# Two row gathers in flight at most, with a wait ahead of each, and the groups written out

## The chip, the cores and the metric

One core of a Trainium2 chip runs the kernel. The metric is the device time of one execution in microseconds (us), the median of several runs. Before the change it is 7219.45 us (three runs, 7197.32 to 7219.56).

## The reference, cut to what matters

The input is x, 32 images of 64 channels and 48 x 48 pixels. A convolution-like stage computes, for each image, the squared positive cosine similarity of all its 2304 pixels and applies it to a projection. Then all 73,728 pixels are nodes of a graph with 262,144 random edges and one self loop per node, 335,872 edges in all. The part that the change touches is the graph attention:

```python
h = (x_flat @ W_gat).reshape(M, HEADS, NUM_EXPERTS)
a_src = (h * att_src).sum(-1)
a_dst = (h * att_dst).sum(-1)
e = jax.nn.leaky_relu(a_src[src] + a_dst[dst], negative_slope=0.2)
e_max = jax.ops.segment_max(e, dst, num_segments=M)
ee = jnp.exp(e - e_max[dst])
denom = jax.ops.segment_sum(ee, dst, num_segments=M)
alpha = ee / (denom[dst] + 1e-16)
msg = h[src] * alpha[:, :, None]
agg = jax.ops.segment_sum(msg, dst, num_segments=M)
```

The node sums go through a layer norm and a top-2 gate, which weighs four small expert networks per pixel; their result is added to x.

## The kernel before, in words

The kernel has two parts. `sort_edges` (L79 to L564) sorts the edges by destination with DVE and TensorE and writes to DRAM, in sorted order, the index of each edge's source row (`gidx`), its destination (`dstd`) and a mark where a new destination begins (`stf`). It also works out, for each of the 8 groups of edges, how many images must be finished before the group's source rows exist (`need`).

`flow` (L567 on) runs the five engines side by side. The image stage, on PE, ACT and DVE, takes the 32 images one after another; for each it writes 2304 rows of 24 numbers (16 values of h, 4 source and 4 destination scores, 96 bytes a row) into the table `htab` in DRAM (SP, L921). SP runs this stage's transfers only, until it is over.

POOL (L1045 to L1143) gathers the rows of the sorted edges. The 335,872 edges are 8 groups (G) of 4 chunks (KCH); a chunk is 82 columns (CW) of 128 edges. One indirect DMA (L1078) fetches 128 rows of `htab`, one for each partition, 12 KB in all, by the indices in one column of `cidx`. That makes 8 x 4 x 82 = 2624 gathers. The chunks alternate between two buffers of `rows`. For a group, POOL waits for the images that it needs (L1089), copies the indices of the group's first edges (`heads`) to `chead`, gathers their rows to `cadh` (L1094) and later copies these to `adh` for DVE (L1108). For a chunk it waits until the buffer's last store has landed (L1099), copies the indices to `cidx` (L1101), issues 10 gathers (EARLY), stores the chunk before to DRAM in one transfer of 984 KB (`raw_d`, L1084), and issues the other 72 gathers. Gathers do not wait for one another: each adds 16 to the semaphore of its buffer, `rows_in[c % 2]`, and only the store waits, for all 82 of its chunk (L1082). Group 0 is written out in the program; groups 1 to 7 are a loop of POOL (L1117), which is why the indices are copied to fixed places.

When the image stage is over, SP loads the stored chunks to `got` (L976), DVE runs the segmented scans on each (L1680 to L1700), and SP stores the result to `seg_d` (L981). After the last chunk, the ends of segments that cross partitions are mended (L1719 to L1745, with 8 gathers to `fix`, L1124, and 8 scatters, L1129). In the last stage POOL gathers one row per pixel from `seg_d` (L1142, 576 gathers to `R`), and DVE, ACT and PE compute the gates and the experts.

Of the kernel before, what the change touches and what calls it, by code (L numbers as in the profile page):

```python
# [16 lines left out]
I32 = mybir.dt.int32  # L17
# [5 lines left out]
P = 128  # L23
# [543 lines left out]
def flow(nc, n, Wc, bc, Wg, att_s, att_d, b_gat, gamma, beta, W1, b1, W2, b2):  # L567
    B, C, NP, HE, NH, NX = n.B, n.C, n.NP, n.HE, n.NH, n.NX
    RW = n.ROW
# [17 lines left out]
    G, W, CW = n.G, n.W, n.CW  # L587
    KCH = W // CW
    NK = G * KCH
    EARLY = 10  # L590
    TW = QT
    EW = 384
    ECH = HALF // EW
# [7 lines left out]
    with ExitStack() as ctx, ExitStack() as early, ExitStack() as late:  # L601
        def sb(name, shape, dt=F32):
            return ctx.enter_context(nc.sbuf_tensor(name, shape, dt))

        def sem(name):
            return ctx.enter_context(nc.semaphore(name))
# [10 lines left out]
        idx = sb("idx", [P, G, W], I32)  # L617
        cidx = sb("cidx", [P, 2, CW], I32)
        heads = sb("heads", [P, G], I32)
        chead = sb("chead", [P, 1], I32)  # L620
        cadh = sb("cadh", [P, RW])
        adh = sb("adh", [P, G, RW])
        pos = sb("pos", [P, NT], I32)
        nidx = sb("nidx", [P, 2, TW], I32)
# [103 lines left out]
        g = ph("ge", [GROWS, 2, NP], F16)  # L728
# [66 lines left out]
        ad_in = sem("ad_in")  # L795
        ad_rdy = sem("ad_rdy")
        ci_rdy = sem("ci_rdy")
        passed = sem("passed")
        sp_passed = sem("sp_passed")
        rows_in = [sem("rows_in0"), sem("rows_in1")]  # L800
        raw_out = [sem("raw_out0"), sem("raw_out1")]
        img_done = sem("img_done")
        ew_in = sem("ew_in")
# [240 lines left out]
        @block.gpsimd  # L1044
        def _(pool):  # L1045
            pool.memset(mean[:, :], 1.0 / C).then_inc(pc, 1)  # L1046
            pool.wait_ge(pc, 1)
            pool.tensor_tensor(centre[:, :], n.ident[0:C, 0:C], mean[:, :], ALU.subtract).then_inc(const_ready, 1)
            pool.tensor_copy(ident16[:, :], n.ident[:, :]).then_inc(const_ready, 1)
            pool.memset(epsc[:, 0:1], 1e-6).then_inc(const_ready, 1)  # L1050
            pool.memset(epsc[:, 1:2], 1e-5).then_inc(const_ready, 1)
            pool.iota(offi[:, :], pattern=[[1, W]], base=0, channel_multiplier=0).then_inc(c_rdy, 1)
            pool.iota(gi[:, :], pattern=[[1, G]], base=0, channel_multiplier=0).then_inc(c_rdy, 1)
            pool.iota(pi[:, :], pattern=[[1, 1]], base=0, channel_multiplier=W).then_inc(c_rdy, 1)
            pool.memset(fix[:, :, :], 0.0).then_inc(f_rdy, 1)
            pool.memset(lows[:, :, :], 0.0)
            pool.memset(highs[:, :, :], 0.0).then_inc(m_rdy, 1)
            pool.memset(epsg[:, :], 1e-5)
            pool.wait_ge(m_rdy, 1)
            for i in range(NX - 1):  # L1060
                pool.memset(lows[:, i + 1, 0:i + 1], 1.0)
                pool.memset(highs[:, i, i + 1:NX], 1.0).then_inc(m_rdy, 1)
            pool.memset(pickf[:, :, :], 0.0).then_inc(pk, 1)
            for k in range(2):
                pool.wait_ge(pk, k + 1)
                pool.affine_select(out=pickf[:, :, :], in_=pickf[:, :, :], compare_op=ALU.not_equal, fill=1.0 / GSPLIT,
                                   base=-k * NX, pattern=[[-1, NX], [0, HID]], channel_multiplier=1).then_inc(pk, 1)
            pool.wait_ge(pk, 3)
            pool.tensor_copy(pick[:, :, :], pickf[:, :, :]).then_inc(pk, 1)
            pool.wait_ge(p_in, 16)  # L1070
            pool.tensor_scalar(pos[:, :], pos[:, :], -1.0, None, ALU.add).then_inc(m_rdy, 1)
            pool.wait_ge(h_in, 16)
            pool.wait_ge(i_in, 16)
            pool.wait_ge(f_rdy, 1)

            def gather(g, c, j0, j1):
                for j in range(j0, j1):
                    pool.indirect_dma_start(out=rows[:, c % 2, j, :], out_offset=None, in_=n.htab,  # L1078
                                            in_offset=bass.IndirectOffsetOnAxis(ap=cidx[:, c % 2, j:j + 1], axis=0)).then_inc(rows_in[c % 2], 16)

            def store_raw(g, c, nth):
                pool.wait_ge(rows_in[c % 2], nth * 16 * CW)  # L1082
                pool.sem_inc(passed, 1)
                pool.dma_start(chunk_of(rawv, g, c), rows[:, c % 2, :, :].rearrange("p j c -> p (j c)")).then_inc(raw_out[c % 2], 16)  # L1084

            def group(g, before):
                one = (lambda t: t[:, bass.ds(g, 1)]) if before else (lambda t: t[:, g:g + 1])
                need = pool.value_load(one(n.need), min_val=16, max_val=16 * B)
                pool.wait_ge(o_hx, need)  # L1089
                pool.sem_inc(passed, 1)  # L1090
                pool.tensor_copy(chead[:, :], one(heads)).then_inc(ci_rdy, 1)  # L1091
                pool.wait_ge(ci_rdy, g * (KCH + 1) + 1)
                pool.sem_inc(passed, 1)
                pool.indirect_dma_start(out=cadh[:, :], out_offset=None, in_=n.htab,  # L1094
                                        in_offset=bass.IndirectOffsetOnAxis(ap=chead[:, 0:1], axis=0)).then_inc(ad_in, 16)
                for c in range(KCH):
                    nth = g * (KCH // 2) + c // 2
                    if before or c >= 2:
                        pool.wait_ge(raw_out[c % 2], nth * 16)  # L1099
                        pool.sem_inc(passed, 1)  # L1100
                    pool.tensor_copy(cidx[:, c % 2, :], one(idx)[:, :, c * CW:(c + 1) * CW].rearrange("p a j -> p (a j)")).then_inc(ci_rdy, 1)  # L1101
                    pool.wait_ge(ci_rdy, g * (KCH + 1) + c + 2)
                    pool.sem_inc(passed, 1)
                    gather(g, c, 0, EARLY)
                    if c == 0:
                        pool.wait_ge(ad_in, 16 * (g + 1))
                        pool.sem_inc(passed, 1)
                        pool.tensor_copy(one(adh).rearrange("p a c -> p (a c)"), cadh[:, :]).then_inc(ad_rdy, 1)  # L1108
                        pool.wait_ge(ad_rdy, g + 1)
                        pool.sem_inc(passed, 1)  # L1110
                    if c:
                        store_raw(g, c - 1, g * (KCH // 2) + (c - 1) // 2 + 1)
                    elif before:
                        store_raw(g - 1, KCH - 1, g * (KCH // 2))
                    gather(g, c, EARLY, CW)
            group(0, False)
            with pool.Fori(1, G) as gg:  # L1117
                group(gg, True)
            store_raw(G - 1, KCH - 1, NK // 2)
            pool.wait_ge(v_fi, 1)  # L1120
            for par in range(2):
                pool.wait_ge(seg_out[par], 16 * (NK // 2))
            for k in range(G):
                pool.indirect_dma_start(out=fix[:, k, :], out_offset=None, in_=n.seg,  # L1124
                                        in_offset=bass.IndirectOffsetOnAxis(ap=fi[:, 0, k:k + 1], axis=0),
                                        bounds_check=E + M - 1, oob_is_err=False).then_inc(fix_in, 16)
            pool.wait_ge(v_fixo, 1)
            for k in range(G):
                pool.indirect_dma_start(out=n.seg, out_offset=bass.IndirectOffsetOnAxis(ap=fi[:, 1, k:k + 1], axis=0),  # L1129
                                        in_=fixo[:, k, :], in_offset=None,  # L1130
                                        bounds_check=E + M - 1, oob_is_err=False).then_inc(fix_out, 16)
            pool.wait_ge(fix_out, 16 * G)
            with pool.Fori(0, B // 2) as it:
                for par in range(2):
                    k = it * 2 + par
                    pool.wait_ge(r_free, k + 1)
                    pool.sem_inc(passed, 1)
                    pool.tensor_copy(nidx[:, par, :], pos[:, bass.ds(k * TW, TW)]).then_inc(n_rdy, 1)
                    pool.wait_ge(n_rdy, k + 1)
                    pool.sem_inc(passed, 1)  # L1140
                    for j in range(TW):
                        pool.indirect_dma_start(out=R[:, par, j, :], out_offset=None, in_=n.seg,  # L1142
                                                in_offset=bass.IndirectOffsetOnAxis(ap=nidx[:, par, j:j + 1], axis=0)).then_inc(r_in[par], 16)  # L1143
# [717 lines left out]
```

## Time and profile before

| | |
|---|---|
| median of three runs | 7219.45 us (7197.32 to 7219.56) |
| the profiled execution | 7196.91 us |
| its span, first to last instruction | 7195.2 us |
| mean granted TensorE clock | 0.797 of full speed |
| busy: PE | 3909.4 us (54%) |
| busy: DVE | 4180.2 us (58%) |
| busy: ACT | 2868.8 us (40%) |
| busy: POOL | 3653.2 us (51%) |
| L1078, the row gathers: count, busy | 2624, 2959.4 us |

The stages in the span are: the sort up to about 1270 us, the image stage from 1378 to 4341 us, the rest of the gathers and the scans to about 6020 us, and the gates and experts to the end. POOL waits for 1271.4 us until `flow` begins and for 791.9 us more until the first group's images are there. A busy share is an average over stages with different limits; what a change in one stage is worth must be read in that stage. For POOL, an indirect DMA is "busy" while its descriptors are made; the time until the data has landed is not part of it.

### The profile page before, as it was taken

Reading aid. Unit: us, or ns where it says so; the run is one execution under the profiler, and the core shown is the slowest. Engines: PE = TensorE matmul, PEld = TensorE weight load, DVE = VectorE, ACT = ScalarE, POOL = GpSimd, SP = SyncE. Lnnn points to the kernel's source line nnn. Section 1 sums busy time; section 2 is a strip of 40 time slices with the busy share of each in tenths; the row PEclk is TensorE's granted clock in tenths of the full one; section 3 lists DMA queues with packets and bytes.
Section 4 is the critical chain, followed back from the end, with each engine's and each line's share of the span. In section 5 each row is a group of like instructions: output and inputs, shape, how many; then the busy total and the mean of one; then the engine's idle time right before and its main releaser. Section 6 shows DMA issues by size and latency. Waiting matters only on the chain.

```text
span 7195.2 us, 67664 instructions
## 1 busy us (share of the span) xinstructions
PE 3909.4 (54%) x19408; PEld 1318.5 (18%) x19408; DVE 4180.2 (58%) x4795; ACT 2868.8 (40%) x3766; POOL 3653.2 (51%) x3461
## 2 busy tenths in 40 slices
PE   0011110499999999999999991000000001888888
PEld 0011110133333333333333330000000000222222
DVE  8999999555555555555555557941111112766666
ACT  0010001577777777777777772100000000454444
POOL 3000000000007777777777778887777775654542
PEclk9965555699999999999999995555555555998889
DMA  1000000011112222222122223321111111222222
GB/s 51 0 0 0 0 0 22 21 30 30 30 27 43 43 50 44 46 41 50 41 49 44 49 44 113 125 60 43 26 45 43 28 43 43 62 60 60 63 62 56
DMA packets 287271, 303.58 MB, mean 42 GB/s; under 512 B 178302, under 2 KB 242025, under 8 KB 286185
## 3 DMA queue, kind: packets, MB, share of 16 engines
q1 hardware_dynamic: 145848, 226.51, 10.3%
q0 software_dynamic: 107840, 72.05, 6.8%
q10 hardware_dynamic: 33280, 1.18, 0.2%
q8 instruction: 167, 2.74, 0.2%
q14 instruction: 136, 1.11, 0.0%
HBM read 139.76 MB, written 140.87 MB: 39 GB/s over the span
## 4 chain that ended last, share of the span: by engine, by line
POOL 42%; PE 15%; issue 15%; DVE 6%; ACT 3%; DMA 0%; DVEq 0%; POOLq 0%; SPq 0%; ACTq 0%
POOL rows L1078 41%; PE acc L1218 4%; PE up L1310 2%; PE gram L1237 2%; PE eacc L1298 2%; PE gram L1238 2%; PE gb L1318 1%; DVE hg L1832 1%; ACT hid L1473 1%; ACT L1473 1%; ACT rel L1405 0%; DVE res L1822 0%; PE misc L1165 0%; PE misc L1192 0%; DVE xs L1788 0%
## 5 line engine op out<-in xcount | busy, mean ns | idle before, releaser
L1078 POOL DMA_INDIRECT rows<-htab_d,cidx x2624 | 2959.4, 1128 | 816.7 <-issue 789.8
L1593 DVE TENSOR_TENSOR s<-rel 128x1024 f32<-128x1024 f32 (+1 forms) x960 | 1071.1, 1118 | 1334.6 <-ACT rel L1405 1329.6
L1405 ACT ACTIVATE rel<-gram 128x1024 f32<-128x1024 f32 (+1 forms) x1440 | 1344.2, 940 | 724.1 <-PE gram L1238 681.4
L1218 PE MATMUL acc<-s,gT 128*64 128x512 f32 (+1 forms) x5760 | 1435.1, 577 | 0.0
L1237 PE MATMUL gram<-hl 128*128 128x512 f16 (+1 forms) x2880 | 1034.0, 364 | 88.7 <-ACT rel L1405 51.0
L1238 PE MATMUL gram<-hl,lh 128*128 128x512 f16 (+1 forms) x2880 | 1020.3, 360 | 0.0
L1274 PE MATMUL tailsT<-ident,tails 128*20 128x128 f32 x24 | 4.4, 364 | 1657.2 <-DVE tails L1719 1657.2
L1442 ACT ACTIVATE FX<-X 128x656 f32<-128x656 f32 x32 | 24.0, 749 | 1583.8 <-DVE X L1689 1583.8
L1142 POOL DMA_INDIRECT R<-seg_d,nidx x576 | 550.4, 956 | 192.3 <-issue 165.3
L241 PE MATMUL turned<-ident,edges 128*128 128x128 f32 x544 | 99.1, 363 | 1007.0 <-DVEq L358 1007.0
L1046 POOL MEMSET mean<- 64x64 f32 x1 | 0.1, 145 | 1271.4 <-POOLq L90 1271.4
L1680 DVE TENSOR_TENSOR A<-got,stg 128x328 f32<-128x328 f32 x32 | 30.3, 946 | 1049.8 <-DMA got<-raw_d 1049.7
L1832 DVE TENSOR_TENSOR hg<-gb,hid 128x768 f32<-128x768 f32 x384 | 367.5, 957 | 339.4 <-ACT hid L1473 280.9
L1473 ACT ACTIVATE hid<-up,b1t 128x768 f32<-128x768 f32 x384 | 345.7, 901 | 538.5 <-PE up L1310 536.1
L1410 ACT ACTIVATE s<-rel 128x1024 f32<-128x1024 f32 (+1 forms) x480 | 466.4, 972 | 20.1
L1237 PEld LDWEIGHTS gram<-hl 128*128 128x128 f16 x2880 | 281.4, 98 | 1050.8 <-issue 721.7
L259 ACT ACTIVATE edges<-turned 128x1024 f32<-128x1024 f32 x68 | 67.7, 1023 | 934.6 <-PE turned L241 934.5
L308 DVE TENSOR_TENSOR edges<-edges 128x2048 f32<-128x2048 f32 (+1 forms) x204 | 412.0, 2019 | 33.8 <-ACT edges L259 26.5
L309 DVE TENSOR_TENSOR edges<-edges 128x2048 f32<-128x2048 f32 (+1 forms) x204 | 410.5, 2012 | 0.0
L1091 POOL COPY chead<-heads 128x1 int32 (+1 forms) x8 | 2.7, 334 | 791.9 <-DMA htab_d<-hx 791.9
L1310 PE MATMUL up<-tne,w 64*128 64x384 f32 x1536 | 400.5, 602 | 0.6 <-DVEq L1733 0.6
L1218 PEld LDWEIGHTS acc<-s,gT 128*64 128x64 f32 x5760 | 285.7, 135 | 552.4 <-issue 518.4
(333 smaller groups left out, 4659.9 us busy)
## 6 DMA issues: line engine op xcount, KB each, us to landing
rows<-htab_d,cidx POOLq DMA_INDIRECT x2624
raw_d<-rows POOLq DMA_DIRECT2D x32, 984.0 KB, 4.1
got<-raw_d SPq DMA_DIRECT2D x32, 984.0 KB, 5.2
seg_d<-got SPq DMA_DIRECT2D x32, 984.0 KB, 3.9
lh<-hl SPq DMA_DIRECT2D x64, 288.0 KB, 4.0
x_d<-x SPq DMA_DIRECT2D x32, 576.0 KB, 2.7
tn_d<-tf SPq DMA_DIRECT2D x32, 576.0 KB, 2.8
tne<-tn_d SPq DMA_DIRECT2D x32, 576.0 KB
```

The source lines that it names most:

```text
L308: dve.tensor_tensor(lo, a, b, ALU.min)
L1078: pool.indirect_dma_start(out=rows[:, c % 2, j, :], out_offset=None, in_=n.htab, in_offset=bass.IndirectOffsetOnAxis(ap=cidx[:, c % 2, j:j ...
L1142: pool.indirect_dma_start(out=R[:, par, j, :], out_offset=None, in_=n.seg, in_offset=bass.IndirectOffsetOnAxis(ap=nidx[:, par, j:j + 1], a ...
L1218: last = pe.matmul(acc[(par + c) % 2][j * C:(j + 1) * C, 0:w], gT[:, par, 2 * k + j, :], s2[:, u % SLOTS, j * w:(j + 1) * w], start=k == 0 ...
L1237: pe.matmul(bank[:, j, 0:w], hl[:, par, pixels], hl[:, par, o:o + w], start=True, stop=False)
L1238: last = pe.matmul(bank[:, j, 0:w], lh[:, par, pixels], hl[:, par, o:o + w], start=False, stop=True)
L1310: last = pe.matmul(up[i % 2][:, h, 0:EW], w1[rows_, k, :], tne[rows_, par, cp * EW:(cp + 1) * EW], start=True, stop=True)
L1405: act.activation(rel[:, t % RELS, 0:2 * w].rearrange("p (j x) -> p j x", j=2), gram[(par + t) % 2][:, :, 0:w], ACT.Relu, scale=1.0 / SPLIT ...
L1410: act.activation(s2[:, t % SLOTS, 0:2 * w], rel[:, t % RELS, 0:2 * w], ACT.Square).then_inc(a_s2, 1)
L1473: act.activation(hid[:, i % 2, :, :], up[i % 2][:, :, 0:EW], ACT.Gelu, bias=b1t[:, i % NX:i % NX + 1]).then_inc(a_hid, 1)
L1593: dve.tensor_tensor(s2[:, t % SLOTS, 0:2 * w], rel[:, t % RELS, 0:2 * w], rel[:, t % RELS, 0:2 * w], ALU.mult).then_inc(v_s2, 1)
L1832: dve.tensor_tensor(hg[:, i % 2, :, :], gb[:, :, 0:EW], hid[:, i % 2, :, :], ALU.mult).then_inc(v_hg, 1)
```

## The change

Each gather waits until the gather before the last has landed. The gathers are counted through the whole program (t); gather t adds 16 to `landed[t % 2]` and, from the third on, waits first until that semaphore stands at 16 x (t // 2). The store of a chunk waits on both semaphores for the counts of all gathers up to the chunk's end. All eight groups are written out, without a loop. The head rows are gathered from `heads` straight to `adh`, without the copies through `chead` and `cadh`, and `ad_rdy` is raised by a plain increment. The increments of `passed` in this part go.

```diff
--- before.py
+++ after.py
@@ -588,6 +588,7 @@
     KCH = W // CW
     NK = G * KCH
     EARLY = 10
+    IN_FLIGHT = 2
     TW = QT
     EW = 384
     ECH = HALF // EW
@@ -617,8 +618,6 @@
         idx = sb("idx", [P, G, W], I32)
         cidx = sb("cidx", [P, 2, CW], I32)
         heads = sb("heads", [P, G], I32)
-        chead = sb("chead", [P, 1], I32)
-        cadh = sb("cadh", [P, RW])
         adh = sb("adh", [P, G, RW])
         pos = sb("pos", [P, NT], I32)
         nidx = sb("nidx", [P, 2, TW], I32)
@@ -797,7 +796,7 @@
         ci_rdy = sem("ci_rdy")
         passed = sem("passed")
         sp_passed = sem("sp_passed")
-        rows_in = [sem("rows_in0"), sem("rows_in1")]
+        landed = [sem(f"landed{f}") for f in range(IN_FLIGHT)]
         raw_out = [sem("raw_out0"), sem("raw_out1")]
         img_done = sem("img_done")
         ew_in = sem("ew_in")
@@ -1075,48 +1074,40 @@
 
             def gather(g, c, j0, j1):
                 for j in range(j0, j1):
+                    t = (g * KCH + c) * CW + j
+                    if t >= IN_FLIGHT:
+                        pool.wait_ge(landed[t % IN_FLIGHT], 16 * (t // IN_FLIGHT))
                     pool.indirect_dma_start(out=rows[:, c % 2, j, :], out_offset=None, in_=n.htab,
-                                            in_offset=bass.IndirectOffsetOnAxis(ap=cidx[:, c % 2, j:j + 1], axis=0)).then_inc(rows_in[c % 2], 16)
-
-            def store_raw(g, c, nth):
-                pool.wait_ge(rows_in[c % 2], nth * 16 * CW)
-                pool.sem_inc(passed, 1)
+                                            in_offset=bass.IndirectOffsetOnAxis(ap=cidx[:, c % 2, j:j + 1], axis=0)).then_inc(landed[t % IN_FLIGHT], 16)
+
+            def store_raw(g, c):
+                end = (g * KCH + c + 1) * CW
+                for f in range(IN_FLIGHT):
+                    pool.wait_ge(landed[f], 16 * ((end - f + IN_FLIGHT - 1) // IN_FLIGHT))
                 pool.dma_start(chunk_of(rawv, g, c), rows[:, c % 2, :, :].rearrange("p j c -> p (j c)")).then_inc(raw_out[c % 2], 16)
 
-            def group(g, before):
-                one = (lambda t: t[:, bass.ds(g, 1)]) if before else (lambda t: t[:, g:g + 1])
-                need = pool.value_load(one(n.need), min_val=16, max_val=16 * B)
+            def group(g):
+                need = pool.value_load(n.need[0:1, g:g + 1], min_val=16, max_val=16 * B)
                 pool.wait_ge(o_hx, need)
                 pool.sem_inc(passed, 1)
-                pool.tensor_copy(chead[:, :], one(heads)).then_inc(ci_rdy, 1)
-                pool.wait_ge(ci_rdy, g * (KCH + 1) + 1)
-                pool.sem_inc(passed, 1)
-                pool.indirect_dma_start(out=cadh[:, :], out_offset=None, in_=n.htab,
-                                        in_offset=bass.IndirectOffsetOnAxis(ap=chead[:, 0:1], axis=0)).then_inc(ad_in, 16)
+                pool.indirect_dma_start(out=adh[:, g, :], out_offset=None, in_=n.htab,
+                                        in_offset=bass.IndirectOffsetOnAxis(ap=heads[:, g:g + 1], axis=0)).then_inc(ad_in, 16)
                 for c in range(KCH):
-                    nth = g * (KCH // 2) + c // 2
-                    if before or c >= 2:
-                        pool.wait_ge(raw_out[c % 2], nth * 16)
-                        pool.sem_inc(passed, 1)
-                    pool.tensor_copy(cidx[:, c % 2, :], one(idx)[:, :, c * CW:(c + 1) * CW].rearrange("p a j -> p (a j)")).then_inc(ci_rdy, 1)
-                    pool.wait_ge(ci_rdy, g * (KCH + 1) + c + 2)
-                    pool.sem_inc(passed, 1)
+                    k = g * KCH + c
+                    if k >= 2:
+                        pool.wait_ge(raw_out[c % 2], (g * (KCH // 2) + c // 2) * 16)
+                    pool.tensor_copy(cidx[:, c % 2, :], idx[:, g, c * CW:(c + 1) * CW]).then_inc(ci_rdy, 1)
+                    pool.wait_ge(ci_rdy, k + 1)
                     gather(g, c, 0, EARLY)
                     if c == 0:
                         pool.wait_ge(ad_in, 16 * (g + 1))
-                        pool.sem_inc(passed, 1)
-                        pool.tensor_copy(one(adh).rearrange("p a c -> p (a c)"), cadh[:, :]).then_inc(ad_rdy, 1)
-                        pool.wait_ge(ad_rdy, g + 1)
-                        pool.sem_inc(passed, 1)
-                    if c:
-                        store_raw(g, c - 1, g * (KCH // 2) + (c - 1) // 2 + 1)
-                    elif before:
-                        store_raw(g - 1, KCH - 1, g * (KCH // 2))
+                        pool.sem_inc(ad_rdy, 1)
+                    if k:
+                        store_raw((k - 1) // KCH, (k - 1) % KCH)
                     gather(g, c, EARLY, CW)
-            group(0, False)
-            with pool.Fori(1, G) as gg:
-                group(gg, True)
-            store_raw(G - 1, KCH - 1, NK // 2)
+            for k in range(G):
+                group(k)
+            store_raw(G - 1, KCH - 1)
             pool.wait_ge(v_fi, 1)
             for par in range(2):
                 pool.wait_ge(seg_out[par], 16 * (NK // 2))
```

## Rows read from the trace of the kernel before

**Rows 1.** The page: the chain that ended last, by line.

```profile
POOL rows L1078 41%; PE acc L1218 4%; PE up L1310 2%; PE gram L1237 2%; PE eacc L1298 2%; PE gram L1238 2%; PE gb L1318 1%; DVE hg L1832 1%; ACT hid L1473 1%; ACT L1473 1%; ACT rel L1405 0%; DVE res L1822 0%; PE misc L1165 0%; PE misc L1192 0%; DVE xs L1788 0%
```

**Rows 2.** The waits of POOL: who waits for whom, us in total, times, longest us.

```profile
POOL rows L1078 <- issue: 789.8, 2591, 0.3
...
POOL rows L1078 <- POOL cidx L1101: 26.1, 32, 0.8
...
POOL cadh L1094 <- POOL chead L1091: 7.0, 8, 1.0
POOL raw_d L1084 <- POOL adh L1108: 6.7, 7, 1.0
```

**Rows 3.** L1078 alone in stretches: us, POOL busy (gathers), clock, DMA share, GB/s.

```profile
2300.00:2800.00 500.00, 386.17 (x345) 0.99 0.21 46
...
5100.00:5300.00 200.00, 152.06 (x146) 0.50 0.18 41
```

**Rows 4.** Timeline, 5010 to 5022 us: start, us, what, idle before.

```profile
5010.48 0.95 DVE L1680 TENSOR_TENSOR A<-got,stg 128x328 f32<-128x328 f32 x1 [92.87 <-DMA got<-raw_d]
...
5021.88 3.62 DVE L1697 TENSOR_TENSOR_SCAN S<-G 128x1660 f32<-128x1660 f32 x1
5022.02 5.43 POOL L1078 DMA_INDIRECT rows<-htab_d,cidx  x1 [0.30 <-issue]
```

**Rows 5.** L1078 as a whole: busy us, mean ns, idle before; then min/median/max, first and last start.

```profile
L1078 POOL DMA_INDIRECT rows<-htab_d,cidx x2624 | 2959.4, 1128 | 816.7 <-issue 789.8
...
L1078 POOL DMA_INDIRECT rows<-htab_d,cidx x2624: 941/947/5437, 2157.5 to 5990.4; - x188
```

**Rows 6.** The chain that ended last, 5990 to 6083 us: start, us, what.

```profile
5990.12 0.30 issue
5990.43 2.32 DMA rows<-htab_d,cidx
...
6080.48 2.40 DMA R<-seg_d,nidx
```

**Rows 7.** The chain at the first cidx, before its first gather.

```profile
2156.69 0.77 issue
```

**Rows 8.** Groups of POOL: busy us, mean ns, idle before by releaser.

```profile
L212 POOL TENSOR_TENSOR signfold<-signfold 128x32 f32<-128x32 f32 (+5 forms) x48 | 30.2, 629 | 3.8
...
L1091 POOL COPY chead<-heads 128x1 int32 (+1 forms) x8 | 2.7, 334 | 791.9 <-DMA htab_d<-hx 791.9
```

**Rows 9.** Timeline of POOL at 2235 us, in group 0.

```profile
2235.19 1.77 POOL L1078 DMA_INDIRECT rows<-htab_d,cidx  x1 [0.30 <-issue]
```

**Rows 10.** DMA issues: count, KB each, median us to landing.

```profile
raw_d<-rows POOLq DMA_DIRECT2D x32, 984.0 KB, 4.1
got<-raw_d SPq DMA_DIRECT2D x32, 984.0 KB, 5.2
seg_d<-got SPq DMA_DIRECT2D x32, 984.0 KB, 3.9
lh<-hl SPq DMA_DIRECT2D x64, 288.0 KB, 4.0
x_d<-x SPq DMA_DIRECT2D x32, 576.0 KB, 2.7
...
xh<-in_x SPq DMA_DIRECT2D x66, 256.0 KB, 4.1
...
htab_d<-hx SPq DMA_DIRECT2D x32, 216.0 KB, 3.5
```

**Rows 11.** PE's matmuls of the image stage: ns min/median/max, first and last start.

```profile
L1237 PE MATMUL gram<-hl x2880: 272/379/634, 1377.8 to 4340.6; 128*128 128x512 f16 x160, 128*128 128x256 f16 x32
```

**Rows 12.** Times to landing of L1094 (heads), L1124 (fix) and L1129 (scatter).

```profile
DMA to landing us min/median/max: 2.2/2.5/3.5
...
DMA to landing us min/median/max: 2.4/2.7/4.9
...
DMA to landing us min/median/max: 2.1/2.1/2.2
```

## The prediction

> **What bounds the kernel now.** The profiled execution spans 7195.2 us and took 7196.91 us on the device; the median of the three runs is 7219.45 us, 22.5 us more. I make the sum against the profiled one and add 22.5 at the end. I call a difference under 0.3% (22 us) no change; that is about what a measurement of this kernel can tell.
>
> I read the page first, then the waits of POOL, then stretches of L1078. On the page the chain of work that ended last lies on POOL's row gathers for 41% of the span [rows 1]. The table of waits shows 789.8 us of idle time ahead of L1078 put down to issue, 2591 times at most 0.3 us, and nothing of its gathers that waits for images; the one long wait for these, 791.9 us, stands ahead of the very first copy of heads (L1091) [rows 2, 8]. The gathers start at 2157.5 us and the last at 5990.4 [rows 5]. So this is a train of 2624 gathers in 3833 us, 1.46 us apiece. Image work ends inside it: L1078 runs 345 gathers in 500 us beside the images and 146 in 200 us near the end [rows 3]. DVE in that last part sits idle 92.87 us before a chunk arrives [rows 4], so it follows POOL. What is behind the last gather is a fixed tail of some 1200 us: a microsecond more per gather train is a microsecond more in the end. Nothing covers it.
>
> An undisturbed gather takes 0.95 us (median 947 ns) and the next one starts 0.30 us later: a period of 1.25 us [rows 5, 6]. The mean is 1128 ns, so 2624 x 0.181 = 475 us are lost in gathers held up beside DVE work; the longest, 5.43 us, lies over a DVE scan of 3.62 us [rows 4, 5].
>
> **What a wait for the gather before last costs.** Now gather t may start only when t-2 has landed. The last gather of the train starts at 5990.43 and lands 2.32 us later; the last one of an R tile takes 2.40 [rows 6]. I take 2.36 from start to landing. Two periods of today are 2.50 us, so already 1.9 gathers are in flight, and the limit of two sits right at the present pace. What decides is the restart, from landing to the next start, of which the trace has no case with a wait on an indirect DMA itself. Bounds: below, the 0.30 us that stand ahead of every gather, wait or not [rows 6]. Above, 0.77 us of issue (idle 0.81 in the table) between a satisfied wait and the first gather behind it, as after the copy of cidx [rows 2, 7]; there the wait is an instruction of its own and POOL's queue is empty. A compute instruction of POOL that waits for its forerunner loses 3.8 us in 48, or 0.08 us [rows 8]. I take 0.30 + 0.08 = 0.38 us: the new wait stands on the gather itself, which can be decoded while it waits.
>
> The Trainium skill (Perfetto Trace Analysis, DMA Instruction — SWDGE) draws the semaphore wait behind decode and push; by it the small restart is right, no run shown here tests it.
>
> **Term A, the wait in a quiet train.** Period (2.36 + 0.38) / 2 = 1.37 instead of 1.25 us: 0.12 x 2624 = 315 us. A held-up gather gives the one before it time to land, so the next wait is free: 475 us at about 0.8 each (durations of 1.77 stand beside 0.95 [rows 9]) are some 590 gathers, 590 x 0.12 = 71 us back. A is 245 us. With the restart at 0.30 it is 0.08 x 2624 - 47 = 163; at 0.81 it is 0.335 x 2624 - 198 = 681.
>
> The Trainium skill (DMA: Bandwidth & Descriptors, Anatomy of one DMA) fits a DMA from this queue with 2.0 us plus bytes / 436e3. For the 12 KB of one gather that gives 2.03 us, a loop of (2.03 + 0.38) / 2 = 1.2 us under today's 1.25, and the change would cost nothing. The trace's 2.32 and 2.40 speak against it; the result it would give is rival 3, worked out there from rows.
>
> **Term B, late landings.** Today a gather that lands late costs nothing, as only the chunk's end waits. With two in flight POOL stands still for it. Late landings come beside large transfers. Per chunk those are raw_d (4.1 us to land), got (5.2) and seg_d (3.9); per image x_d, tn_d of the same size, lh, xh and htab_d (2.7 + 2.7 + 4.0 + 4.1 + 3.5) [rows 10]. That is 32 x 13.2 = 422 us, and 24 images (the image stage lasts from 1377.8 to 4340.6 us for 32, 92.6 us each, and the gathers start at 2157 [rows 11]) x 17.0 = 408 us: 830 us. How late? Head gathers land in 2.5 us at the median and 3.5 at most, the fix gathers in 2.7 and at most 4.9 [rows 12]. I take 3.5, some 1.2 later than alone: the period in this time is 1.97 us, 830 / 1.97 = 421 gathers, each 0.6 us longer: 253 us. Bounds: 0 if the disturbed stretches are short, and with 4.9 (2.5 later, period 2.62) 317 x 1.25 = 397 us.
>
> **Term C, what is removed.** Eight copies of heads (0.33 us and 0.88 idle behind them, of which the 0.30 before any gather stay) and eight of adh (taken as long as those of heads, and 0.96 idle, 6.7 us over 7) [rows 2, 8]: 8 x 0.91 + 8 x 1.29 = 18 us gone. On the head gather nothing is queued but ten gathers, and it has long landed when its wait is reached; the increment of ad_rdy then costs nothing. The wait of store_raw for both semaphores costs nothing either: the 10 gathers (EARLY) ahead of it could only start once all of the old chunk had landed. The loads of need, the waits for o_hx and raw_out, and the copies of cidx stay. The registers and the loop branch go, all run ahead of the engine; 0. Writing out 8 groups makes a longer program; group 0 is written out today and shows the same gaps of 0.30 us [rows 9], so 0. Bounds of these zeros: 20 us either way.
>
> Queues behind the new waits: on POOL everything is a gather or the raw store, which are late with them. SP's loads of got, and DVE behind them, follow as they do now; DVE has 92 us of slack per chunk. PE, ACT and DVE in the image stage wait for nothing from POOL.
>
> **Sum.** 7196.9 + 245 + 253 - 18 = 7677; plus 22.5: 7700 us.
>
> **Rivals.**
> 1. *The wait holds back the issue itself.* Then the restart is 0.81. A = 681, so 7219 + 681 + 253 - 18 = 8135 us. For it: every wait followed by a gather that the trace has shows it [rows 2, 7]. Against: those waits are separate instructions.
> 2. *A large transfer stops the gathers altogether.* The 830 us count in full, in place of B: 7219 + 245 + 830 - 18 = 8276. For it: the raw store goes out on the gathers' own queue, directly ahead of them. Against: head gathers are at most 1 us later than their median.
> 3. *The waits are hidden.* If a landing takes 2.1 us with a restart under 0.4 (the scatter lands in 2.1 at the median [rows 12]), the loop is below 1.25 and only C remains: 7201 us, within the 22 us. This needs both terms to be absent, and gathers land later than scatters in every row.
> 4. *Faster.* The same as 3, and in addition POOL is less often inside a descriptor write when DVE takes over: if the share of 76% (0.95 of 1.25) fell to 69%, 9% of the 475 us of hold-ups, 43 us, would go: 7219 - 18 - 43 = 7158. It decides only where landing plus restart is under 2.5 us; at 2.74 it is outweighed six times by A alone.
>
> **Numbers.** The forecast gets 0.60, rival 1 0.27, rival 2 0.07, rivals 3 and 4 0.03 each. The forecast's own range is 7219 + 163 + 0 - 18 = 7364 to 7219 + 245 + 397 - 18 = 7843. Its bottom needs both bounds at once, so I begin at 7420, and reach to 8190 to hold rival 1. Slower 0.94, same 0.03, faster 0.03.
>
> **What would show it.** L1078 still x2624 with a median near 0.95 us; idle before it no longer 0.30 <-issue but mostly <-DMA rows<-htab_d, about 0.4 to 0.5 us in quiet (0.63 or more for rival 1); about 130 rather than 146 gathers in a quiet 200 us, under 120 for rival 1; the last gather at some 6470 us instead of 5990; the tail behind it still 1200 us; L1091 and L1108 gone. Fewer than 15% of L1078's idle time on DMA, or a last gather before 6100 us, would refute me. Where in a chunk the longest idles stand tells B from A: behind the raw store and the got transfer, 2 or 3 us each.

## The result, and the profile after

| | before | after |
|---|---|---|
| median | 7217.04 us (10 runs) | 7630.55 us (10 runs, 7615.11 to 7685.58) |
| ratio | | 1.0588, 95% interval 1.0559 to 1.0616 |
| span of the profiled execution | 7195.2 us | 7644.5 us |
| first and last row gather start | 2157.5 and 5990.4 us | 2155.6 and 6418.3 us |
| from the last gather's start to the end | 1204.8 us | 1226.2 us |

Slower by 5.9%, where 7700 us was forecast, 6.7% over the 7219.45 of then. The rows of the page that answer to [rows 1] and [rows 5] (the first two are the chain that ended last, by engine and by line; the third is L1078's successor: busy us and mean ns, idle before):

```profile
DMA 41%; PE 15%; POOL 9%; issue 9%; DVE 6%; ACT 2%; DVEq 0%; SPq 0%; ACTq 0%; POOLq 0%
DMA rows<-htab_d,cidx 41%; POOL rows L1080 8%; PE acc L1209 4%; PE up L1301 3%; PE eacc L1289 2%; PE gram L1228 2%; PE gram L1229 2%; PE gb L1309 1%; DVE hg L1823 1%; ACT hid L1464 1%; ACT L1464 0%; ACT rel L1396 0%; DVE res L1813 0%; PE misc L1156 0%; PE misc L1183 0%
...
L1080 POOL DMA_INDIRECT rows<-htab_d,cidx x2624 | 2896.2, 1104 | 1329.3 <-DMA rows<-htab_d,cidx 1037.8
```

The 41% of the chain that was POOL's gathers is now 41% DMA and 8% gathers: the train is no longer paced by the making of descriptors but by landings. The waits of POOL (us in total, times, longest us), which answer to [rows 2]:

```profile
POOL rows L1080 <- DMA rows<-htab_d,cidx: 1037.8, 1806, 5.8
POOL adh L1093 <- DMA htab_d<-hx: 792.6, 1, 792.6
...
POOL rows L1080 <- issue: 279.0, 787, 3.7
```

1806 of 2624 gathers now start when a landing lets them, where all but 33 were put down to issue before. The wait for the first images is the same 792 us; nothing moved ahead of the train. L1080 alone in stretches, as in [rows 3]:

```profile
2300.00:2800.00 500.00, 340.12 (x305) 0.99 0.21 45
...
5400.00:5600.00 200.00, 135.61 (x132) 0.50 0.18 40
5600.00:5800.00 200.00, 137.90 (x140) 0.50 0.13 24
```

305 gathers in 500 us where there were 345, and 132 to 140 in 200 us where there were 146. The last stretch of the chain before the final store shows the new loop most plainly (start, us, what; [rows 6] before):

```profile
6412.66 0.26 issue
6412.92 2.35 DMA rows<-htab_d,cidx
6415.28 0.26 issue
6415.53 2.47 DMA rows<-htab_d,cidx
6418.00 0.26 issue
6418.26 2.39 DMA rows<-htab_d,cidx
```

A gather takes 2.35 to 2.47 us from start to landing, and the next but one starts 0.26 us after that. Two gathers share this loop of about 2.63 us, so a quiet period is 1.32 us against 1.25. That explains the small idle times, but not the longest. These stand behind the store of a chunk (timeline of a quiet chunk: start, us, what, idle before):

```profile
5573.74 0.58 POOL L1087 DMA_DIRECT2D raw_d<-rows  x1
5574.62 0.97 POOL L1080 DMA_INDIRECT rows<-htab_d,cidx  x1 [0.30 <-issue]
5575.90 0.95 POOL L1080 DMA_INDIRECT rows<-htab_d,cidx  x1 [0.30 <-issue]
5578.07 0.33 SPq L975 DMA_DIRECT2D got<-raw_d  x1
5578.58 0.95 POOL L1080 DMA_INDIRECT rows<-htab_d,cidx  x1 [1.74 <-DMA rows<-htab_d,cidx]
5578.70 0.35 SPq L980 DMA_DIRECT2D seg_d<-got  x1
...
5579.83 0.95 POOL L1080 DMA_INDIRECT rows<-htab_d,cidx  x1 [0.30 <-issue]
...
5586.45 1.26 POOL L1080 DMA_INDIRECT rows<-htab_d,cidx  x1 [5.67 <-DMA rows<-htab_d,cidx]
```

The gathers at index 10 and 11 of the chunk start at once. Index 12 waits for 10, which landed late behind the raw store's data: 1.74 us. Index 14 waits for 12, which was issued 0.5 us after SP's load of got and 0.1 us before SP's store of the chunk before to seg_d, 984 KB each: taking 0.26 off 5586.45, it landed at 5586.2, 7.6 us after its start. Before, no gather waited for a landing, and such landings cost nothing. The two stalls do not stand in the same chunks. The one at index 12 is over 1 us in 29 of the 32. The one at index 14 is 5.2 to 5.8 us in the last 14 chunks and at most 1.7 in the 18 before them: SP loads nothing to got before the image stage is over (first load at 4368.5 us), and only from the store at 4714.5 on does each load follow its raw store within 5 us.

**Where the 449 us of the spans lie.** The train, from the first gather's start to the last one's, is 4262.7 us long instead of 3833.0, 430 more; the tail is 21 us longer, and the train begins 2 us earlier. I counted the time above 0.305 us from the end of each gather to the start of the next in both traces; POOL's own copies and stores in between are part of it. It is 568 us after and 75 before: 493 more. Of the 568, 393 stand in 233 gaps of over 1 us and 175 in all the others. The gathers' own busy time fell by 63 us (2959.4 to 2896.2), probably since fewer of them are under way when DVE holds them up, which no run tests by itself: 493 - 63 = 430.

### The profile page after: what moved, and what is told of

Same layout as the page of the kernel before. It is cut to its first block, busy times and chain, and to the rows that moved or that the text cites. A ratio compares the mean times of both kernels' runs of the same rounds, so it can differ in the third digit from the quotient of the medians.

```text
span 7644.5 us, 67408 instructions
## 1 busy us (share of the span) xinstructions
PE 3938.8 (52%) x19408; PEld 1325.0 (17%) x19408; DVE 4180.6 (55%) x4795; ACT 2868.8 (38%) x3766; POOL 3579.6 (47%) x3444
## 4 chain that ended last, share of the span: by engine, by line
DMA 41%; PE 15%; POOL 9%; issue 9%; DVE 6%; ACT 2%; DVEq 0%; SPq 0%; ACTq 0%; POOLq 0%
DMA rows<-htab_d,cidx 41%; POOL rows L1080 8%; PE acc L1209 4%; PE up L1301 3%; PE eacc L1289 2%; PE gram L1228 2%; PE gram L1229 2%; PE gb L1309 1%; DVE hg L1823 1%; ACT hid L1464 1%; ACT L1464 0%; ACT rel L1396 0%; DVE res L1813 0%; PE misc L1156 0%; PE misc L1183 0%
## 5 line engine op out<-in xcount | busy, mean ns | idle before, releaser
L1080 POOL DMA_INDIRECT rows<-htab_d,cidx x2624 | 2896.2, 1104 | 1329.3 <-DMA rows<-htab_d,cidx 1037.8
```

## The experiments

The theory after the comparison: the loss is landing plus restart, shared by two gathers, and behind it the late landings. The rivals were a price of each wait as such, a price of the written-out program, and my rival 1, a restart of 0.8 us.

**No limit (e1).** The changed kernel without the wait ahead of a gather, with one landing count for each buffer:

```diff
-                    if t >= IN_FLIGHT:
-                        pool.wait_ge(landed[t % IN_FLIGHT], 16 * (t // IN_FLIGHT))
-                                            ...).then_inc(landed[t % IN_FLIGHT], 16)
+                                            ...).then_inc(rows_in[c % 2], 16)
```

> The changed kernel (groups written out, head rows straight to adh) without the wait ahead of each gather; the landings are counted per buffer again, as before. Theory: the whole loss comes from the wait, so this is the kernel before less the removed copies: 7217 - 18 = 7200 us, last gather near 5972 us, idle ahead of gathers 0.30 each. Rival: the written-out program or the direct head gather costs something of its own: then more than 7240 us, with idle times over 0.31 ahead of gathers.

Measured: 7193.14 us, ratio to before 0.9968 (0.994 to 0.9996), last gather at 5952.5 us. The waits of POOL in its trace:

```profile
POOL rows L1077 <- issue: 789.6, 2591, 0.3
POOL rows L1077 <- POOL cidx L1094: 8.4, 31, 0.3
```

The idle times are back to 0.3 us each, and the wait behind the copy of cidx fell from 26.1 [rows 2] to 8.4 us, since the increments of `passed` between them are gone. So writing out the groups costs nothing that can be seen, and the loss is the limit's. The kernel is 0.3% faster than before, where term C had 18 us; the interval only just excludes no change. In the traces the train is 37.7 us shorter than before (3795.3 against 3833.0), of which the shorter waits behind cidx are 17.7; term C left these out.

**Three and four in flight (e2, e3).** `IN_FLIGHT = 3` and `IN_FLIGHT = 4` in place of 2, nothing else.

> The changed kernel with three gathers in flight on three semaphores. Theory: what costs is landing plus restart, 2.37 + 0.26 = 2.63 us in the changed trace; over three gathers that is 0.88 us, under the 1.25 of POOL itself, so only the latest landings still stop POOL: 7230 to 7280 us. Rival: each wait has a price of its own, however many are in flight: then near 7630 us.

> Four in flight on four semaphores. Theory: 2.63 / 4 = 0.66 us, and a landing may be 2.4 us late before it costs: within 20 us of the kernel with no limit, 7200 to 7225 us. Rival (a price of each wait): near 7630 us.

Measured: 7278.93 us with three, ratio 1.011 (1.0073 to 1.0147); 7208.47 us with four, ratio 0.9988 (0.9961 to 1.0014). The waits, first of three, then of four in flight:

```profile
POOL rows L1080 <- issue: 743.4, 2419, 2.3
POOL rows L1080 <- DMA rows<-htab_d,cidx: 159.6, 174, 4.5
```

```profile
POOL rows L1080 <- issue: 770.7, 2528, 0.3
POOL rows L1080 <- DMA rows<-htab_d,cidx: 64.8, 64, 3.7
```

The gathers are the same, and so is the number of their waits but for one or two at the start. The gathers that the trace shows waiting for a landing fall from 1806 to 174 and 64. A wait that is already met has no price that can be seen; the rival falls. Both forecasts hit, the one for three only at the upper end of its range. What is left with three is late landings alone, up to 4.5 us: the small idle times of the quiet loop are gone, and the loss is 86 us over the kernel with no limit.

**One in flight (e4).** `IN_FLIGHT = 1`: it measures landing plus restart, since every gather waits for the one ahead of it.

> One in flight: every gather waits for the one ahead of it, so the idle time ahead of each is landing after the end of the instruction plus restart. Theory: 1.42 + 0.26 = 1.68 us idle at the median in quiet, a quiet period of 2.63 us, and with hold-ups and late landings about 2.85 us times 2624: last gather near 9600 us, time near 10800 us. If the restart were my 0.38: quiet idle 1.80 us, near 11100 us. If the restart were 0.77 to 0.81 (wait ahead of the issue): idle 2.2 us, near 12200 us.

Measured: 10909.31 us, one run; last gather at 9646.3 us. The timeline of POOL in a quiet stretch:

```profile
9302.01 0.95 POOL L1080 DMA_INDIRECT rows<-htab_d,cidx  x1 [1.79 <-DMA rows<-htab_d,cidx]
9304.62 0.95 POOL L1080 DMA_INDIRECT rows<-htab_d,cidx  x1 [1.67 <-DMA rows<-htab_d,cidx]
9307.29 0.95 POOL L1080 DMA_INDIRECT rows<-htab_d,cidx  x1 [1.72 <-DMA rows<-htab_d,cidx]
9309.91 0.95 POOL L1080 DMA_INDIRECT rows<-htab_d,cidx  x1 [1.68 <-DMA rows<-htab_d,cidx]
```

Starts are 2.61 to 2.67 us apart. Half of that, 1.32 us, is the quiet period with two. The forecast from 0.26 us was 10800, from 0.38 it was 11100: the measured time lies between, nearer to the first, and the trace has 0.26 us from the landing to the start ahead of 2552 of the 2624 gathers.

**The wait apart from its gather (e5).**

```diff
                         pool.wait_ge(landed[t % IN_FLIGHT], 16 * (t // IN_FLIGHT))
+                        pool.sem_inc(passed, 1)
```

> The changed kernel (two in flight) with the wait as an instruction of its own: an increment of the semaphore passed stands between the wait and its gather. Theory: the changed kernel's restart of 0.26 us is small because the gather is decoded while it waits; with the wait apart the decoding comes after it, and the restart becomes the 0.77 to 0.81 us of the row behind the copy of cidx. Quiet period (2.37 + 0.80) / 2 = 1.59 us, idle 0.64 at the median, time near 8130 us (my rival 1). Rival: the increment costs POOL nothing and the time stays near 7630 us.

Measured: 8230.73 us, one run. The timeline of POOL in a quiet stretch:

```profile
6602.53 0.94 POOL L1081 DMA_INDIRECT rows<-htab_d,cidx  x1 [0.80 <-DMA rows<-htab_d,cidx]
6603.86 0.95 POOL L1081 DMA_INDIRECT rows<-htab_d,cidx  x1 [0.39 <-issue]
6605.60 0.95 POOL L1081 DMA_INDIRECT rows<-htab_d,cidx  x1 [0.80 <-DMA rows<-htab_d,cidx]
6607.04 0.95 POOL L1081 DMA_INDIRECT rows<-htab_d,cidx  x1 [0.49 <-issue]
```

One added increment ahead of each gather makes the kernel 600 us slower. Starts two apart are 3.07 and 3.18 us, where the chain of the changed kernel has 2.6; between a landing and the start it frees lie 0.80 us in this trace, 0.26 in that one. So rival 1 told the truth about waits that are an instruction of their own, and my forecast about those on the gather itself. The Trainium skill (Perfetto Trace Analysis, DMA Instruction — SWDGE) has the wait behind decode and push; these two traces fit it, 0.26 us where decoding can come ahead of the wait and 0.80 where it can't. No run separates the decoding of the gather from the increment's own time: both lie in the 0.80.

**The store twice, with the limit and without (e6, e7).** A second store of 984 KB behind the raw store, to the place in `seg_d` that is overwritten later; the counts of `raw_out` are doubled where they are waited for.

```diff
-                pool.dma_start(chunk_of(rawv, g, c), ...).then_inc(raw_out[c % 2], 16)
+                for view in (rawv, segv):
+                    pool.dma_start(chunk_of(view, g, c), ...).then_inc(raw_out[c % 2], 16)
```

> The changed kernel with a second store of 984 KB behind each raw store, from the same buffer to the place in seg_d that is overwritten later. Theory: the third gather behind the store (index 12 of a chunk), which waits for the first one behind it, starts 1.7 us late because that one lands behind the store's data on the same queue; a second store adds its whole transfer to that: 1.7 becomes about 5.8 us, 32 x 4.1 + 32 x 0.6 of issue = 150 us, 7780 us. Rival: late landings have nothing to do with the store: only the issue, 7650 us.

> The same second store without any limit on the gathers, as the control. Theory: the late landings cost nothing there: 32 x 0.6 = 19 us of issue and some 4 us in the tail over the kernel with no limit (7193 us): 7216 us. Rival: the second store slows the gathers' own issue or transfer: over 7280 us.

Measured: 7718.64 us with the limit, ratio to before 1.07 (1.0657 to 1.0743), so 88 us over the changed kernel; 7194.51 without it, ratio 0.9969 (0.9948 to 0.9989), 1 us over e1. The timeline of e6 behind a store:

```profile
5991.93 0.58 POOL L1088 DMA_DIRECT2D raw_d<-rows  x1
5992.49 0.58 POOL L1088 DMA_DIRECT2D seg_d<-rows  x1
5993.38 1.01 POOL L1080 DMA_INDIRECT rows<-htab_d,cidx  x1 [0.30 <-issue]
5994.69 0.98 POOL L1080 DMA_INDIRECT rows<-htab_d,cidx  x1 [0.30 <-issue]
...
5999.06 0.94 POOL L1080 DMA_INDIRECT rows<-htab_d,cidx  x1 [3.39 <-DMA rows<-htab_d,cidx]
```

A transfer that 2624 free gathers do not feel costs 88 us when only two may be out. The mechanism holds, but I mis-sized it: the stall at index 12 grew by 1.65 us here, not by 4.1, so the landing times of the two stores do not simply add up; why is not shown. Over all 32 chunks the stalls at index 12 hold 58 us more than in the changed kernel's trace, and the issue of the second stores is 19 us. The gathers' own busy time is 15 us less, and the train of this trace is 59 us longer; the rest of the 88 us of the medians no trace explains.

**An eighth of the load of got (e8).**

```diff
-                sp.dma_start(got[...], chunk_of(rawv, g, c)).then_inc(got_in[c % 2], 16)
+                part = CW * RW // 8
+                sp.dma_start(got[...][:, 0:part], chunk_of(rawv, g, c)[:, 0:part]).then_inc(got_in[c % 2], 16)
```

The program also sets got to zero once, and the first load waits for that.

> The changed kernel in which SP loads only the first eighth of the columns of each chunk to got, 123 KB of 984; the rest of got stays at zeros or what was there, so the sums downstream are not those of the reference. Theory: the stall of 5.5 us ahead of the gather at index 14 of a chunk comes from the load of got; with an eighth of the bytes it falls under 1 us, 4.5 to 5 us x 32 = 145 to 160 us less, some 5 us less in the tail: 7470 us. Rival: the stall comes from the raw store or from the limit itself: it stays, 7625 us.

Measured: 7571.74 us, ratio to before 1.0484 (1.0447 to 1.0521), 59 us under the changed kernel; the train of its trace is 68 us shorter. The timeline behind a store:

```profile
5888.57 0.58 POOL L1090 DMA_DIRECT2D raw_d<-rows  x1
...
5892.91 0.33 SPq L977 DMA_DIRECT2D got<-raw_d  x1
5893.48 0.36 SPq L982 DMA_DIRECT2D seg_d<-got  x1
5893.48 0.94 POOL L1083 DMA_INDIRECT rows<-htab_d,cidx  x1 [1.81 <-DMA rows<-htab_d,cidx]
5894.73 0.95 POOL L1083 DMA_INDIRECT rows<-htab_d,cidx  x1 [0.30 <-issue]
...
5897.91 0.94 POOL L1083 DMA_INDIRECT rows<-htab_d,cidx  x1 [2.24 <-DMA rows<-htab_d,cidx]
```

The stall at index 14 fell from 5.67 to 2.24 us and the one at index 12 stayed. So the size of the got load makes about 3.4 of the 5.7 us, and the rival (all of it from the raw store or the limit) falls. My expectation, a stall under 1 us and 150 us less, failed in two ways: some 2 us of stall remain, and I counted 32 chunks where only the last 14 have this stall. Over the whole train the stalls at index 14 hold 46 us less. What holds the remaining 2 us is open. The nearest candidate is the full store of 984 KB to seg_d, which SP still issues beside the gather at index 12; no run took it away.

## Why the prediction was right, point by point

- **The bound.** Right: the train moved by 430 us and the end by 449. The tail, which I had called fixed, is 21 us longer; it varies by itself (last section).
- **Landing.** 2.36 us taken, 2.35 to 2.47 in the new chain. The rival that has no loss (3) falls with it. So does the Trainium skill's fit of 2.0 us plus bytes / 436e3 (DMA: Bandwidth & Descriptors, Anatomy of one DMA), taken for such a gather: by an estimate from its 2.03 us and the restart of 0.26 the quiet period would be 1.15 us and would not bind.
- **Restart.** Taken 0.38, measured 0.26 (1359 times in the changed kernel's trace). I had set 0.30 as the lower bound since every gather has this gap ahead of it, wait or not. That bound was wrong, though in the harmless direction: a gap between two instructions in a queue is not a floor for the time from a semaphore to a start. The upper bound of 0.81 was sound, with 0.80 measured in e5.
- **Term A.** Taken 245 us. All gaps up to 1 us hold 175 us, so it was too large, as (2.37 + 0.26) / 2 is 1.32 and not 1.37. Some 20 of the 175 us are POOL's copies and stores.
- **Term B.** Taken 253 us, with 397 as the upper bound; the gaps over 1 us hold 393. Some 15 of these stand at copies of cidx, 11 gaps that would be there anyway: 378. This term came out half as large again as forecast. I spread it over 421 gathers of 0.6 us each; in truth 233 gaps have 1.69 us on average, some of over 5 us behind gathers like the one that landed 7.6 us after its start. In one of the last 14 chunks the two stalls take 1.74 - 0.30 + 5.67 - 0.30 = 6.8 us.
- **Hold-ups.** I took back 71 us inside A for waits that a held-up gather hides. The busy time itself fell by 63 us besides, which I had priced at 43 us in rival 4 and at nothing in the sum.
- **Term C.** 18 us taken; e1 shows 0.3%, some 23 us, and 38 us in the train of its trace, with the shorter waits behind cidx that I had at nothing.
- **The sum.** 480 us were forecast against the 449 of the spans. That it came so close is in part luck: A too large and the hold-ups left out pulled one way, B too small the other. The mechanism, a loop of landing and restart with late landings on top, is what the runs show.
- **The rivals.** Rival 1 is refuted for this kernel and shown for another (8135 us forecast, 8230.73 measured in e5). Rival 2, 8276 us, is too dear as a whole, but near to what happens in the last 14 chunks, where the load of got takes 6.1 us to land (median) and index 14 stands idle for 5.2 to 5.8. In the image stage, which I had given half of its 830 us, the gaps above 1 us hold 203 us; which of its transfers cause them was not tried.
- **Signs.** The last gather was forecast at 6470 us and came at 6418; 130 gathers in a quiet 200 us, measured 132 to 140; idle 0.4 to 0.5 us in quiet, mostly 0.30 to 0.47. The median of the gathers' own time stayed 947 ns. The longest idle times stand behind the raw store and the load of got, as said, but not with 2 or 3 us each: 1.7 and 5.7.

## What to carry to other kernels

In a quiet stretch a limit on transfers in flight costs nothing as long as (landing + restart) / limit is under the time that the issuing engine needs for one anyway, and late landings need more slots on top: here 2.63 us against 1.25 asks for three, and four were needed before the kernel was no slower than the one before the change (5.9%, 1.1%, none). The limit made stalls of transfers that had been free, the raw store and the load of got; other large transfers should be looked at in the same way. If an engine must wait for a landing before an indirect DMA, put the wait on the DMA's own instruction and nothing between: here 0.26 against 0.80 us. Of the versions here, the one without limit and with the groups written out is the fastest, by 0.3% over the kernel before.

## What the hardware showed that I had not expected

- A gather restarts 0.26 us after the landing that it waits for, less than the 0.30 us that lie between two gathers of which neither waits.
- A single gather of 12 KB took 7.6 us to land when SP had issued a load of 984 KB half a microsecond before it and issued a store of 984 KB right behind it; alone it takes 2.4. With the load cut to an eighth the stall fell from 5.67 to 2.24 us; the store was not varied.
- The tail after the last gather is not fixed. It was 1204.8 us before, 1226.2 after, 1284.4 with no limit and 1212.0 with four in flight, with the same instructions. The granted TensorE clock goes with it (1090 us of the last stage in each: busy us and instructions of PE, PEld, DVE, ACT and POOL, then the clock, the DMA share and GB/s):

```profile
6101.00:7191.00 1090.00, 927.43 (x4028) 264.57 (x4028) 726.56 (x1410) 521.64 (x569) 529.22 (x574) 0.89 0.26 60
```

```profile
6529.00:7619.00 1090.00, 935.76 (x3934) 264.11 (x3934) 716.27 (x1398) 513.42 (x560) 529.13 (x574) 0.86 0.25 59
```

```profile
6063.00:7153.00 1090.00, 964.74 (x3680) 265.11 (x3680) 681.37 (x1328) 481.57 (x527) 527.88 (x574) 0.78 0.24 56
```

These are the kernels before, after and with no limit: a mean clock of 0.89, 0.86 and 0.78 of full speed goes with the tails of 1205, 1226 and 1284 us. These are means over both levels, 0.50 and 0.99 of full speed [rows 3]. The traces of the other runs stand in the same order: the longer the tail, the lower the mean clock from the last gather to the end, from 0.85 at 1204.8 us to 0.77 at 1284.4. One profile of the kernel with no limit would by its span of 7236.9 us have looked slower than before; ten runs show it 0.3% faster. What lowers the clock in one execution and not in another is open.
